# A two-layer decoder on eight cores: small loads on three semaphores, a silu that stays in PSUM, two weight rests ahead of the third norm

## The chip, the cores and the metric

One Trainium2 chip, 8 cores, each of which works on one batch row; nothing is exchanged between cores. The time is the device time of the slowest core in microseconds.

## The reference

Each row x has 100 tokens of 256 channels; the context has 361 tokens of 192 channels. Two layers follow each other, and each is three residual blocks behind a layer norm:

```
x = x + L0_attn(layernorm(x))        # 16 heads, no mask
x = x + L0_xattn(layernorm(x), ctx)  # 16 heads, context of 361
x = x + L0_ffn(layernorm(x))         # shared part of 512 hidden and 16 routed experts of 64
x = x + L1_attn(layernorm(x))        # 16 heads, causal, with biases
x = x + L1_xattn(layernorm(x), ctx)  # one head
x = x + L1_ffn(layernorm(x))         # 8 experts of 704, top 2
```

Both feed-forwards are silu(x @ gate) * (x @ up), times the routing weight of the expert, @ down. The experts are all computed and weighted with the routing weight, which is zero for those that were not chosen.

## The kernel before, in words

The program writes out one instruction stream for each engine, with semaphores between them. SP issues the loads, POOL makes small constants and weight rests, ACT (ScalarE) rounds weights, takes exponentials and silus and empties PSUM, DVE (VectorE) does norms, softmax, routing and the products of the feed-forwards, PE (TensorE) the matmuls.

**Split weights.** The products of the feed-forwards are made in fp32r with the weights in two parts: ACT writes a rounded copy (line 451), and POOL subtracts it from the raw weights (the rest, line 367). PE then does three products (lines 1218 to 1220). `rests(f, pieces)` in lines 357 to 368 is POOL's loop, one piece of 512 to 768 columns after the other. Three pieces of the second feed-forward's third chunk are subtracted by DVE instead (`weight_rest`, line 680), in the last part of the first feed-forward, and so are the first pieces of late chunks in the second feed-forward.

**The first feed-forward** has 3 chunks of 512 hidden columns; chunk 0 is the shared part, 1 and 2 are the experts. For each chunk PE makes gate and up, ACT the silu of the gate (line 546), DVE the product with up. For chunks 1 and 2 DVE first multiplies silu with the routing weights, spread over 64 columns each (line 916, into `tw`), and then with up (line 922). PE turns the result (line 1248), ACT copies it rounded (line 555), DVE makes its rest (line 938), and PE multiplies with the down weights. PE's order is gate and up of 0, of 1, turn 0, gate and up of 2, turn 1, down 0, turn 2, down 1, down 2. DVE's order is the router with chunk 0's product in it, chunk 1, rest of 0, chunk 2, rest of 1, one weight rest, rest of 2, two weight rests, and the addition to x (line 964).

**The norms.** DVE makes mean and variance (lines 650 to 654), POOL the power -0.5 (line 342, `inverse_deviation`), DVE the scaled x (line 664), PE the turn (line 1000). POOL's power stands in its queue between the weight rests, so it starts only when what is ahead of it there is done.

**The loads.** SP issues x, context and the early weights, then chunks 0 and 1 of the first feed-forward (1536 KB each), then, when the keys of the first cross-attention are split, eight copies in SBUF that stack them (`kS`, line 307), four for each half of the heads, the second four only when the first four have landed. Then come chunk 2 and twelve small loads (`l1`, lines 309 to 315), all on one semaphore: router weights, biases, and the weights of layer 1's attention and of its keys. When x is complete for the second time, the chunks of the second feed-forward follow. POOL waits for all twelve in line 396, ACT in line 610, PE in line 1274. Then POOL splits the router's weights (lines 399 and 401), PE makes the context keys of layer 1 (line 1015), and the third norm and the first feed-forward follow.

The context keys' heads 0 to 7 use the first four stacks, heads 8 to 15 the second four (line 1128).

Of the kernel before, what the change touches and what calls it, by code (L numbers as in the profile page):

```python
# [23 lines left out]
ACT = mybir.ActivationFunctionType  # L24
# [13 lines left out]
EPS = 1e-5  # L38
# [32 lines left out]
def decoder(nc, x_in, ctx_in, mask_in, ident_in, hmask_in, causal_in,  # L71
# [8 lines left out]
    with stack:  # L80
# [131 lines left out]
        centred, mv = ps[0:T, 5, 0:D], ps[0:T, 5, 510:512]  # L212


        ld = sems("ld", "x ident hmask const w0 kv0 x0 l1")
        f_in = [stack.enter_context(nc.semaphore(f"f_in{c}")) for c in range(2 * FFN[1].per_region)]
        ln = sems("ln", "stat aggr var centred rstd norm turned xT_act xT_dve")
        x_done = sems("x", "done").done
        att_names = "qk_mm q_evac v_mm v_evac k_evac staged staged_pool s_mm mx sub exp tr_mm pt_evac pv_mm rec o_done "
        att = [sems("a0", att_names), sems("a1", att_names + "bias aT_mm aT_evac wo_mm")]  # L220
# [6 lines left out]
        ff = [sems(f"f{f}", "g_mm u_mm silu tw h tr_mm hT hTl down") for f in range(2)]  # L227
        weights = [sems(f"w{f}", "rounded rounded_pool rest_pool rest_dve" if f == 0 else "rounded rest_pool rest_dve") for f in range(2)]
        result = sems("out", "stored")
        L1_LOADS = 12  # L230


        PIECES = (6, 3)
# [30 lines left out]
        def gate_bank(f, c):  # L264
            return (0, 2, 7)[c] if f == 0 else 2 * (c % 2)
# [15 lines left out]
        @block.sync  # L281
        def _(sp):
            sp.dma_start(x[:], x_in).then_inc(ld.x, 16)
            sp.dma_start(ctx[:, :, 0:S], ctx_in).then_inc(ld.kv0, 16)
            sp.dma_start(wkv0[:], wkv0_in).then_inc(ld.kv0, 16)
            for dst, src in ((wq0, wq0_in), (wo0, wo0_in)):
                sp.dma_start(dst[:], src).then_inc(ld.x0, 16)
            sp.dma_start(mask[:], mask_in.partition_broadcast(T)).then_inc(ld.x0, 16)

            def load_chunk(f, c):  # L290
                start, _, end = chunk_columns(f, c % FFN[f].per_region)
                region = raw[f][c // FFN[f].per_region % 2]
                src = (ffn0_in, ffn1_in)[f][c // FFN[f].per_region]
                sp.dma_start(region[:, start:end], src[:, start:end]).then_inc(arrival(f, c)[0], 16)

            for c in range(FFN[0].chunks - 1):
                load_chunk(0, c)

            low, high = slice(0, 64), slice(64, 128)
            for m in range(KD):  # L300
                sp.wait_ge(x0.kh, m + 1)
                sp.wait_ge(x0.kl, m + 1)
                if m > 0:
                    sp.wait_ge(x0.stacked, 64 * m)
                for g, rows, dst, src in ((2 * m, low, low, kTh), (2 * m, low, high, kTl),
                                          (2 * m + 1, high, high, kTh), (2 * m + 1, high, low, kTl)):
                    sp.dma_start(kS[dst, g, :].bitcast(F32), src[rows, m, :].bitcast(F32)).then_inc(x0.stacked, 16)  # L307
            load_chunk(0, FFN[0].chunks - 1)
            l1 = [(rT[0], r0_in), (rT[1], r1_in), (bqkx, bqkx_in), (wkvx, wkvx_in), (wqkv1, wqkv1_in), (bqk1, bqk1_in),
                  (wo1, wo1_in), (wqxT, wqxT_in)]  # L310
            for dst, src in l1:
                sp.dma_start(dst[:], src).then_inc(ld.l1, 16)  # L312
            rows = [(cb0, cb0_in), (bv1, bv1_in), (bo1, bo1_in), (bvx, bvx_in)]
            for dst, src in rows:
                sp.dma_start(dst[:], src.partition_broadcast(T)).then_inc(ld.l1, 16)
            assert len(l1) + len(rows) == L1_LOADS
            sp.wait_ge(x_done, 2)
            for c in range(FFN[1].per_region):
                load_chunk(1, c)

            used = {0: [(ff[0].u_mm, 1)], 1: [(ff[0].u_mm, 2), (ff[0].down, 1)], 2: [(ff[0].u_mm, 3), (ff[0].down, 2)],
                    3: [(ff[0].down, 3)]}
            for i in range(FFN[1].per_region):
                for sem, n in used[i]:
                    sp.wait_ge(sem, n)
                load_chunk(1, FFN[1].per_region + i)
            for c in range(RESIDENT, FFN[1].chunks):
                sp.wait_ge(ff[1].down, c - RESIDENT + 1)
                load_chunk(1, c)
            sp.wait_ge(x_done, 6)  # L330
            sp.dma_start(out, x[:]).then_inc(result.stored, 16)
            sp.wait_ge(result.stored, 16)
# [3 lines left out]
        def _(pool):  # L336
# [1 line left out]
            pool.wait_ge(pool_made.mhalf, 1)  # L338

            def inverse_deviation(n):  # L340
                pool.wait_ge(ln.var, n + 1)
                pool.tensor_tensor(rstd[:], veps[:], mhalf[:], ALU.pow).then_inc(ln.rstd, 1)  # L342

            pool.memset(V[:, :, HD:HD + 1], 1.0).then_inc(pool_made.ones, 1)
# [48 lines left out]
                                       hmask[:, heads].unsqueeze(2).broadcast_to([128, HG, T]), ALU.mult).then_inc(x0.staged_pool, 1)  # L393
            rests(0, own[0][3:9])

            pool.wait_ge(ld.l1, 16 * L1_LOADS)
            for f in range(2):
                E = FFN[f].E
                pool.tensor_copy(rhl[f][:, :, 0:E], rT[f][:]).then_inc(route[f].split, 1)
# [1 line left out]
                pool.tensor_tensor(rhl[f][:, :, E:2 * E], rT[f][:], rhl[f][:, :, 0:E].bitcast(F32), ALU.subtract) \  # L401
                    .then_inc(route[f].split, 1)
            pool.tensor_scalar(bqk1[:, 0, :], bqk1[:, 0, :], QSCALE, None, ALU.mult).then_inc(scaled.biases, 1)
            inverse_deviation(2)
            rests(0, own[0][9:])
            rests(1, own[1][:4])
            inverse_deviation(3)
            rests(1, own[1][4:6])
            stage_keys(1)

            pool.wait_ge(ln.norm, 4 * KD)
            pool.tensor_tensor(x[:], x[:], bo1[:], ALU.add).then_inc(att[1].bias, 1)
            rests(1, own[1][6:12])
# [12 lines left out]
        def _(act):  # L426
# [112 lines left out]
            def feed_forward(f):  # L539
                F, q, r = FFN[f], ff[f], route[f]  # L540

                def silu(c):
                    act.wait_ge(q.g_mm, c + 1)
                    if f == 1 and c >= 2:
                        act.wait_ge(q.h, c - 1)
                    act.activation(sg[c % len(sg)][:, 0:F.W], ps[0:T, gate_bank(f, c), 0:F.W], ACT.Silu).then_inc(q.silu, 1)  # L546

                def evac(c):
                    i = c % F.per_region
# [57 lines left out]
                act.activation(dst, ps[0:dst.shape[0], (2, 3, 0)[i], 0:S], ACT.Copy, scale=-XSCALE).then_inc(x1.m_evac, 1)  # L607

            round_weights(0, len(by_act[0]) - rounded_pieces[0] - 2)
            act.wait_ge(ld.l1, 16 * L1_LOADS)  # L610
            x1_key(0)
            round_weights(0, 1)
            feed_forward(0)
# [30 lines left out]
        def _(dve):  # L644
            def layer_norm(n, meanwhile=None):
                if n == 0:
                    dve.wait_ge(ld.x, 16)
                else:
                    dve.wait_ge(x_done, n)
                dve.bn_stats(stats[:], x[:]).then_inc(ln.stat, 1)  # L650
                dve.wait_ge(ln.stat, n + 1)
                dve.bn_aggr(mv, stats[:]).then_inc(ln.aggr, 1)
                dve.wait_ge(ln.aggr, n + 1)
                dve.tensor_scalar(veps[:], mv[:, 1:2], EPS, None, ALU.add).then_inc(ln.var, 1)  # L654
                for k in range(KD):
                    cols = slice(128 * k, 128 * k + 128)
                    dve.tensor_scalar(centred[:, cols], x[:, cols], mv[:, 0:1], None, ALU.subtract).then_inc(ln.centred, 1)
# [180 lines left out]
            def router(f, meanwhile=None):  # L838
# [19 lines left out]

                lg = lg0[:] if f == 0 else lg1[:, 0:E]
                dve.wait_ge(pool_made.marks, 6)  # L860
                if f == 0:
                    dve.memset(scores_at[0][:, E0 + 1:], 0.0).then_inc(r.pads, 1)
                    dve.memset(scores_at[0][:, E0:E0 + 1], 1e-20).then_inc(r.pads, 1)
# [39 lines left out]
            def feed_forward(f):  # L903
                F, q, r = FFN[f], ff[f], route[f]

                def gated(c):
# [7 lines left out]
                    elif f == 0:  # L914
                        e0, n_e = (c * F.W - HS0) // H0, F.W // H0
                        dve.tensor_tensor(tw[n][:].rearrange("p (e r) -> p e r", e=n_e),  # L916
                                          sg[c % len(sg)][:].rearrange("p (e r) -> p e r", e=n_e),
                                          comb[:, e0:e0 + n_e].unsqueeze(2).broadcast_to([T, n_e, H0]), ALU.mult) \
                            .then_inc(q.tw, 1)
                        dve.wait_ge(q.tw, c)  # L920
# [47 lines left out]


            layer_norm(3)  # L970
            self_attention(1)


# [17 lines left out]
        def _(pe):  # L991
# [279 lines left out]
                down(F.chunks - 2)  # L1271
                down(F.chunks - 1)

            pe.wait_ge(ld.l1, 16 * L1_LOADS)
            for m in range(KD):
                context_keys(m, 2 + m, wkvx, S).then_inc(x1.k_mm, 1)
            layer_norm(2)
            context_values(0, 4, wkvx).then_inc(x1.v_mm, 1)
            feed_forward(0)


            def query_keys(m, bank):
# [134 lines left out]
```

## Time and profile before

| | us |
|---|---|
| median of 3 runs | 163.67 (163.43 to 164.48) |
| the profiled execution | 163.8 |
| its span, core 5, the slowest | 162.0 |
| the other cores' spans (0, 1, 2, 3, 4, 6, 7) | 159.6, 157.7, 160.8, 155.8, 157.4, 160.9, 157.1 |
| busy on core 5: PE, DVE, ACT, POOL | 140.8, 92.8, 94.5, 106.1 |

The span is the time from the first to the last instruction of a core; the 1.8 us between it and the time of the execution lie outside. All times in rows count from the start of the span of the core that is read, core 5 unless another is named. PE busy is no sign of a full engine, since matmuls are pipelined. PEclk is the granted clock of TensorE as a share of 2.4 GHz; 0.50 is the lower of its two levels.

### The profile page before, as it was taken

How to read it: one execution, taken by the hardware profiler on the slowest of the kernel's cores; microseconds unless marked ns; L12 is line 12 of the kernel's file. 1: busy time of each engine (PE TensorE's matmuls, PEld its weight loads, DVE VectorE, ACT ScalarE, POOL GpSimd, SP SyncE). 2: the span in 40 equal slices, each digit the busy share in tenths (PEclk: the TensorE clock that was granted, in tenths of full speed). 3: DMA queues.
4: the chain of work that ended last, by engine and by line, in shares of the span. 5: the costliest groups of instructions: out<-in, count | busy, mean ns of one | idle time of the engine just before them, and what ended most of it. 6: DMA issues, size and time to landing. Idle time of an engine off the chain costs nothing.

```text
span 162.0 us, 2715 instructions; the slowest of 8 cores (155.8 to 162.0 us)
## 1 busy us (share of the span) xinstructions
PE 140.8 (87%) x938; PEld 112.6 (69%) x938; DVE 92.8 (57%) x231; ACT 94.5 (58%) x204; POOL 106.1 (65%) x100
## 2 busy tenths in 40 slices
PE   7199999989947998069999997899999899999992
PEld 2086786667724675069477654479999899989992
DVE  0436646998751279996667152553525478686331
ACT  2013775799970796046796457344347696895230
POOL 1306138899326999900699958199908999999900
PEclk9999999999996899758999999999999999999999
DMA  4899983368938999103990000000289999920000
GB/s 105 232 276 217 332 277 113 88 203 251 326 124 266 320 316 362 55 0 95 352 376 8 0 0 0 0 4 0 74 296 365 324 293 342 346 107 0 0 4 25
DMA packets 6429, 27.84 MB, mean 172 GB/s; under 512 B 1692, under 2 KB 3024, under 8 KB 4496
## 3 DMA queue, kind: packets, MB, share of 16 engines
q1 hardware_dynamic: 5874, 26.77, 51.0%
q10 hardware_dynamic: 542, 0.90, 2.1%
q8 instruction: 8, 0.13, 0.3%
q14 instruction: 5, 0.04, 0.1%
HBM read 26.82 MB, written 0.10 MB: 166 GB/s over the span
## 4 chain that ended last, share of the span: by engine, by line
PE 50%; DMA 23%; DVE 9%; SPq 8%; ACT 5%; issue 2%; POOL 0%; ACTq 0%; DVEq 0%
DMA w_raw<-ffn_in 9%; PE ps L1218 8%; PE ps L1219 8%; PE ps L1220 8%; DMA bvx<-bvx_in 6%; DVE tw L916 5%; DMA ident<-ident_in 4%; DMA kS<-kTl 4%; SPq L312 3%; PE ps L1042 3%; PE ps L1010 3%; PE ps L1015 3%; PE ps L1248 2%; SPq L307 2%; PE ps L1057 2%
## 5 line engine op out<-in xcount | busy, mean ns | idle before, releaser
L367 POOL TENSOR_TENSOR w_rest<-w_raw,w_rounded 128x512 fp32r<-128x512 f32 (+2 forms) x55 | 88.3, 1642 | 12.6 <-ACT w_rounded L451 12.4
L451 ACT ACTIVATE w_rounded<-w_raw 128x704 fp32r<-128x704 f32 (+2 forms) x64 | 44.6, 745 | 6.2 <-DMA w_raw<-ffn_in 6.1
L1218 PE MATMUL ps<-w_rounded,xh 128*100 128x352 f32 (+1 forms) x76 | 25.6, 336 | 0.0
L1219 PE MATMUL ps<-w_rest,xh 128*100 128x352 f32 (+1 forms) x76 | 25.4, 334 | 0.0
L1220 PE MATMUL ps<-w_rounded,xl 128*100 128x352 f32 (+1 forms) x76 | 25.3, 333 | 0.0
L1218 PE MATMUL ps<-w_rounded,hiddenTh 128*100 128x256 f32 x56 | 17.5, 312 | 0.8 <-DVE hiddenTl L938 0.8
L928 DVE SCALAR_TENSOR_TENSOR hidden<-sg,comb,ps 100x352 f32<-100x352 f32 x16 | 9.2, 578 | 13.7 <-PE ps L1220 9.8
L342 POOL TENSOR_TENSOR rstd<-veps,mhalf 100x1 f32<-100x1 f32 x6 | 3.3, 554 | 20.0 <-DVE veps L654 20.0
L1219 PE MATMUL ps<-w_rest,hiddenTh 128*100 128x256 f32 x56 | 16.3, 291 | 0.0
L1220 PE MATMUL ps<-w_rounded,hiddenTl 128*100 128x256 f32 x56 | 16.2, 289 | 0.0
L555 ACT ACTIVATE hiddenTh<-ps 128x300 fp32r<-128x300 f32 (+2 forms) x19 | 7.8, 410 | 13.3 <-PE ps L1248 13.3
L938 DVE TENSOR_TENSOR hiddenTl<-ps,hiddenTh 128x300 fp32r<-128x300 f32 (+2 forms) x19 | 8.8, 463 | 9.9 <-ACT hiddenTh L555 9.5
L680 DVE TENSOR_TENSOR w_rest<-w_raw,w_rounded 128x704 fp32r<-128x704 f32 (+1 forms) x11 | 14.2, 1301 | 0.0
L546 ACT ACTIVATE sg<-ps 100x352 f32<-100x352 f32 (+1 forms) x19 | 9.2, 482 | 8.6 <-PE ps L1220 8.6
L1248 PE MATMUL ps<-ident,hidden 100*128 100x100 f32 x56 | 8.6, 265 | 5.8 <-DVE hidden L922 5.8
L1220 PEld LDWEIGHTS ps<-w_rounded,xl 128*100 128x100 f32 x76 | 12.5, 164 | 0.8
L1219 PEld LDWEIGHTS ps<-w_rest,xh 128*100 128x100 f32 x76 | 12.5, 164 | 0.7
L1218 PEld LDWEIGHTS ps<-w_rounded,xh 128*100 128x100 f32 x76 | 12.5, 164 | 0.7
L995 PE MATMUL ps<-idle 128*128 128x512 bf16 x33 | 11.2, 455 | 1.2 <-DVE idle L746 1.2
L1248 PEld LDWEIGHTS ps<-ident,hidden 100*128 100x128 f32 x56 | 7.3, 151 | 6.7 <-DVE hidden L922 6.2
L1218 PEld LDWEIGHTS ps<-w_rounded,hiddenTh 128*100 128x100 f32 x56 | 9.7, 174 | 1.4 <-DVE hiddenTl L938 1.4
L521 ACT ACTIVATE pX<-pX,mx 100x361 f32<-100x361 f32 x16 | 9.5, 600 | 0.5 <-DVE mx L777 0.5
(181 smaller groups left out, 271.9 us busy)
## 6 DMA issues: line engine op xcount, KB each, us to landing
w_raw<-ffn_in SPq DMA_DIRECT2D x12, 1088.0 KB, 7.0
w_raw<-ffn_in SPq DMA_DIRECT2D x3, 1536.0 KB, 17.2
w_raw<-ffn_in SPq DMA_DIRECT2D x4, 960.0 KB, 7.2
wqkv<-wqkv_in ACTq DMA_DIRECT2D x1, 768.0 KB, 7.4
wqkv<-wqkv_in SPq DMA_DIRECT2D x1, 768.0 KB
wq<-wq_in SPq DMA_DIRECT2D x1, 512.0 KB
wo<-wo_in SPq DMA_DIRECT2D x1, 512.0 KB
wkv<-wkv_in SPq DMA_DIRECT2D x1, 384.0 KB, 9.7
```

The source lines that it names most:

```text
L367: pool.tensor_tensor(rest[f][s][:, cols], raw[f][s][:, cols], rounded[f][s][:, cols].bitcast(F32), ALU.subtract).then_inc(weights[f].rest_ ...
L451: act.activation(rounded[f][s][:, cols], raw[f][s][:, cols], ACT.Copy).then_inc(weights[f].rounded, 1)
L521: act.activation(pX[:, h % RING, 0:S], pX[:, h % RING, 0:S], ACT.Exp, scale=-1.0, bias=mx[:, h:h + 1], accum_out=sm[:, h:h + 1]).then_inc( ...
L546: act.activation(sg[c % len(sg)][:, 0:F.W], ps[0:T, gate_bank(f, c), 0:F.W], ACT.Silu).then_inc(q.silu, 1)
L680: dve.tensor_tensor(rest[1][s][:, cols], raw[1][s][:, cols], rounded[1][s][:, cols].bitcast(F32), ALU.subtract) \
L928: dve.scalar_tensor_tensor(h, sg[c % len(sg)][:, 0:F.W], comb[:, e:e + 1], up, ALU.mult, ALU.mult) \
L938: dve.tensor_tensor(hiddenTl[c % 2][:, 0:n, :], ps[:, turned_bank(f, c), 0:n * T].rearrange("p (b t) -> p b t", b=n), hiddenTh[c % 2][:, 0 ...
L995: pe.matmul(ps[:, bank, :], idle[:, 0:128], idle[:], start=True, stop=True)
L1218: pe.matmul(out, lh, rh, start=start, stop=False)
L1219: pe.matmul(out, lh, rl, start=False, stop=False)
L1220: return pe.matmul(out, ll, rh, start=False, stop=stop)
L1248: last = pe.transpose(ps[:, turned_bank(f, c), T * j:T * j + T], hidden[:, 128 * b:128 * b + 128], ident[0:T, 0:T])
```

## The change

It does four things.

- The twelve late loads are on three semaphores: `r` (two router weights, bias of layer 1's attention, correction bias), `xkv` (weights and bias for layer 1's context keys) and `l1` (the other six). The engines wait for the one that they need. The first two groups are issued before chunk 2, the third behind it.
- Chunk 1 of the first feed-forward is issued behind the first four stack copies, not ahead of them.
- ACT writes the silu of chunks 1 and 2 of the first feed-forward back into the PSUM bank of the gate; DVE's line 916 reads it from there. Chunk 0 is as before.
- POOL makes two weight rests of the first feed-forward before the third norm's power instead of behind it.

The norm's three semaphores for mean, variance and their sum are one, which counts to three for each norm.

```diff
-            for c in range(FFN[0].chunks - 1):
-                load_chunk(0, c)
-
+            load_chunk(0, 0)
...
+                if m == 0:
+                    load_chunk(0, 1)
+            for dst, src in ((rT[0], r0_in), (rT[1], r1_in), (bqk1, bqk1_in)):
+                sp.dma_start(dst[:], src).then_inc(ld.r, 16)
+            sp.dma_start(cb0[:], cb0_in.partition_broadcast(T)).then_inc(ld.r, 16)
+            for dst, src in ((bqkx, bqkx_in), (wkvx, wkvx_in)):
+                sp.dma_start(dst[:], src).then_inc(ld.xkv, 16)
+            load_chunk(0, 2)
+            l1 = [(wqkv1, wqkv1_in), (wo1, wo1_in), (wqxT, wqxT_in)]
...
+            rows = [(bv1, bv1_in), (bo1, bo1_in), (bvx, bvx_in)]
...
-            pool.wait_ge(ld.l1, 16 * L1_LOADS)
+            pool.wait_ge(ld.r, 16 * R_LOADS)
...
+            rests(0, own[0][9:11])
             inverse_deviation(2)
-            rests(0, own[0][9:])
+            rests(0, own[0][11:])
             rests(1, own[1][:4])
             inverse_deviation(3)
             rests(1, own[1][4:6])
             stage_keys(1)
+            pool.wait_ge(ld.l1, 16 * L1_LOADS)
             pool.wait_ge(ln.norm, 4 * KD)
...
-                    act.activation(sg[c % len(sg)][:, 0:F.W], ps[0:T, gate_bank(f, c), 0:F.W], ACT.Silu).then_inc(q.silu, 1)
+                    gate = ps[0:T, gate_bank(f, c), 0:F.W]
+                    act.activation(gate if f == 0 and c > 0 else sg[c % len(sg)][:, 0:F.W], gate, ACT.Silu).then_inc(q.silu, 1)
...
-            act.wait_ge(ld.l1, 16 * L1_LOADS)
+            act.wait_ge(ld.xkv, 16 * XKV_LOADS)
             x1_key(0)
...
+                dve.wait_ge(ld.r, 16 * R_LOADS)
...
-                                          sg[c % len(sg)][:].rearrange("p (e r) -> p e r", e=n_e),
+                                          ps[0:T, gate_bank(f, c), 0:F.W].rearrange("p (e r) -> p e r", e=n_e),
                                           comb[:, e0:e0 + n_e].unsqueeze(2).broadcast_to([T, n_e, H0]), ALU.mult) \
...
             layer_norm(3)
+            dve.wait_ge(ld.l1, 16 * L1_LOADS)
             self_attention(1)
...
-            pe.wait_ge(ld.l1, 16 * L1_LOADS)
+            pe.wait_ge(ld.xkv, 16 * XKV_LOADS)
             for m in range(KD):
                 context_keys(m, 2 + m, wkvx, S).then_inc(x1.k_mm, 1)
             layer_norm(2)
             context_values(0, 4, wkvx).then_inc(x1.v_mm, 1)
             feed_forward(0)
+            pe.wait_ge(ld.l1, 16 * L1_LOADS)
```

## Rows read from the trace of the kernel before

**Rows 1.** The cores: span and mean granted clock.
```profile
core 0: 159.6 us, clock 0.979
...
core 5: 162.0 us, clock 0.968
```

**Rows 2.** The chain of waits of core 5: start, us, what.
```profile
22.15 6.78 DMA kS<-kTl
...
31.40 0.57 SPq L294
...
61.15 8.21 DVE tw L916
```

**Rows 3.** The timeline of DVE, core 5: start, us, line, operation.
```profile
58.77 0.69 DVE L913 TENSOR_TENSOR hidden<-sg,ps 100x512 f32<-100x512 f32 x1 [0.80 <-ACT sg L546]
...
70.47 0.68 DVE L916 TENSOR_TENSOR tw<-sg,comb 100x512 f32<-100x512 f32 x1
...
75.25 1.75 DVE L680 TENSOR_TENSOR w_rest<-w_raw,w_rounded 128x704 fp32r<-128x704 f32 x2
77.09 0.42 DVE L964 TENSOR_TENSOR x<-x,ps 100x256 f32<-100x256 f32 x1
```

**Rows 4.** The timeline of POOL, core 5.
```profile
44.20 1.28 POOL L367 TENSOR_TENSOR w_rest<-w_raw,w_rounded 128x512 fp32r<-128x512 f32 x1 [2.83 <-ACT w_rounded L451]
49.74 0.21 POOL L399 CAST rhl<-rT 128x32 fp32r<-128x32 f32 x1 [4.26 <-DMA bvx<-bvx_in]
...
50.88 0.56 POOL L342 TENSOR_TENSOR rstd<-veps,mhalf 100x1 f32<-100x1 f32 x1
51.41 17.39 POOL L367 TENSOR_TENSOR w_rest<-w_raw,w_rounded 128x512 fp32r<-128x512 f32 x13
```

**Rows 5.** Stretches of core 5: busy time of each engine, clock, DMA share, GB/s.
```profile
31.40:41.00 9.60, 9.06 (x96) 6.76 (x98) 8.74 (x38) 9.59 (x34) 9.44 (x10) 1.00 0.80 224
...
49.70:54.10 4.40, 4.37 (x10) 2.59 (x11) 0.61 (x2) 1.08 (x2) 4.20 (x9) 0.61 0.99 327
55.40:64.40 9.00, 8.94 (x43) 6.19 (x42) 7.05 (x23) 8.02 (x14) 9.00 (x8) 1.00 0.99 331
...
70.10:73.60 3.50, 3.48 (x18) 3.48 (x19) 3.06 (x5) 1.87 (x3) 0.00 (x0) 0.50 0.00 0
73.60:77.10 3.50, 3.50 (x30) 3.46 (x29) 2.25 (x4) 2.86 (x5) 0.00 (x0) 0.95 0.42 117
```

**Rows 6.** The timeline of PE, core 5.
```profile
33.96 0.39 PE L1139 MATMUL ps<-kS,qmh 128*100 128x362 f32 x1
...
49.73 4.39 PE L1015 MATMUL ps<-ctx,wkvx 96*128 96x361 f32 x8 [3.21 <-DMA bvx<-bvx_in]
53.95 0.34 PE L1000 MATMUL ps<-ident,xn 100*128 100x100 f32 x2
```

**Rows 7.** The timelines of POOL and PE, core 3, at the third norm.
```profile
45.70 0.56 POOL L342 TENSOR_TENSOR rstd<-veps,mhalf 100x1 f32<-100x1 f32 x1 [1.35 <-DVE veps L654]
...
46.70 0.56 PE L1000 MATMUL ps<-ident,xn 100*128 100x100 f32 x2
```

**Rows 8.** The timelines of POOL, PE and DVE, core 0.
```profile
44.54 1.28 POOL L367 TENSOR_TENSOR w_rest<-w_raw,w_rounded 128x512 fp32r<-128x512 f32 x1 [2.79 <-ACT w_rounded L451]
...
50.54 0.34 PE L1000 MATMUL ps<-ident,xn 100*128 100x100 f32 x2
...
75.07 0.42 DVE L964 TENSOR_TENSOR x<-x,ps 100x256 f32<-100x256 f32 x1
```

**Rows 9.** The timelines of DVE and POOL, core 5, second feed-forward.
```profile
132.28 2.25 DVE L680 TENSOR_TENSOR w_rest<-w_raw,w_rounded 128x704 fp32r<-128x704 f32 x1
...
133.74 2.37 POOL L367 TENSOR_TENSOR w_rest<-w_raw,w_rounded 128x704 fp32r<-128x704 f32 x1
```

**Rows 10.** POOL's line 367 between 62 and 70: count, shortest/median/longest ns, first and last start.
```profile
L367 POOL TENSOR_TENSOR w_rest<-w_raw,w_rounded x5: 1282/1687/1736, 61.3 to 67.1; 128x704 fp32r<-128x704 f32 x3, 128x512 fp32r<-128x512 f32 x2
```

**Rows 11.** DMA issues: count, KB each, median us from issue to landing.
```profile
w_raw<-ffn_in SPq DMA_DIRECT2D x3, 1536.0 KB, 17.2
```

More of the change, by code:

```diff
@@ L212, in decoder @@
         centred, mv = ps[0:T, 5, 0:D], ps[0:T, 5, 510:512]
-        ld = sems("ld", "x ident hmask const w0 kv0 x0 l1")
+        ld = sems("ld", "x ident hmask const w0 kv0 x0 r xkv l1")
         f_in = [stack.enter_context(nc.semaphore(f"f_in{c}")) for c in range(2 * FFN[1].per_region)]
-        ln = sems("ln", "stat aggr var centred rstd norm turned xT_act xT_dve")
+        ln = sems("ln", "moments centred rstd norm turned xT_act xT_dve")
         x_done = sems("x", "done").done
@@ L229, in decoder @@
         result = sems("out", "stored")
-        L1_LOADS = 12
+        R_LOADS, XKV_LOADS, L1_LOADS = 4, 2, 6
         PIECES = (6, 3)
@@ L307, in _ @@
                     sp.dma_start(kS[dst, g, :].bitcast(F32), src[rows, m, :].bitcast(F32)).then_inc(x0.stacked, 16)
-            load_chunk(0, FFN[0].chunks - 1)
-            l1 = [(rT[0], r0_in), (rT[1], r1_in), (bqkx, bqkx_in), (wkvx, wkvx_in), (wqkv1, wqkv1_in), (bqk1, bqk1_in),
-                  (wo1, wo1_in), (wqxT, wqxT_in)]
+                if m == 0:
[7 more added lines that the diff above has]
+            l1 = [(wqkv1, wqkv1_in), (wo1, wo1_in), (wqxT, wqxT_in)]
             for dst, src in l1:
                 sp.dma_start(dst[:], src).then_inc(ld.l1, 16)
-            rows = [(cb0, cb0_in), (bv1, bv1_in), (bo1, bo1_in), (bvx, bvx_in)]
+            rows = [(bv1, bv1_in), (bo1, bo1_in), (bvx, bvx_in)]
             for dst, src in rows:
@@ L340, in inverse_deviation @@
             def inverse_deviation(n):
-                pool.wait_ge(ln.var, n + 1)
+                pool.wait_ge(ln.moments, 3 * n + 3)
                 pool.tensor_tensor(rstd[:], veps[:], mhalf[:], ALU.pow).then_inc(ln.rstd, 1)
@@ L649, in layer_norm @@
                     dve.wait_ge(x_done, n)
[L650 to L654, printed above, removed]
+                dve.bn_stats(stats[:], x[:]).then_inc(ln.moments, 1)
+                dve.wait_ge(ln.moments, 3 * n + 1)
+                dve.bn_aggr(mv, stats[:]).then_inc(ln.moments, 1)
+                dve.wait_ge(ln.moments, 3 * n + 2)
+                dve.tensor_scalar(veps[:], mv[:, 1:2], EPS, None, ALU.add).then_inc(ln.moments, 1)
                 for k in range(KD):
```

## The prediction

> **What bounds the kernel now.** I read the view of the cores first: core 5 is the slowest with 162.0 us, core 0 has 159.6 [rows 1]. The profiled execution took 163.8 us, so 1.8 us lie outside the span of core 5; the median of the runs is 163.67, 0.13 below, and the sum below is made against 163.8. Then the chain of waits of core 5. The reader should look in it for pieces far longer than the work they name. One stands out: the product tw<-sg,comb of line 916 holds the chain for 8.21 us from 61.15 [rows 2]. The same line takes 0.68 us at 70.47, and its neighbour of the same 100x512 size with one operand in PSUM 0.69 us at 58.77 [rows 3]. So about 7.5 us of the piece are no arithmetic. What ends them is seen on POOL: it runs 13 weight rests without a gap from 51.41 for 17.39 us, to 68.80 [rows 4], and line 916 ends at 69.36, 0.56 us behind the last of them. Line 916 reads sg and comb, both in SBUF; the product at 58.77 reads PSUM and SBUF and runs in the midst of the same 13 rests at its plain length. Hence the reading: a DVE product with two SBUF inputs stands still while POOL works through its rests, one with a PSUM input does not. TensorE has nothing to do meanwhile and comes back at the lower of its two levels: clock 0.50 (1.2 of 2.4 GHz) from 70.1 to 73.6, 18 instructions, against 30 in the next 3.5 us at 0.95 [rows 5].
>
> The second piece is earlier. PE idles 3.21 us, to 49.73, for bvx, the last of the twelve late loads, and then does the context keys in 4.39 us [rows 6] at a clock of 0.61 [rows 5]. POOL idles 4.26 us for the same load before it may split the router's weights, and the third norm's power (line 342) stands behind that in its queue, at 50.88 [rows 4].
>
> **The loads, the two rests and the third norm.** The r, xkv and l1 semaphores take apart what one semaphore joined. The r and xkv loads are issued before chunk 2 of the first feed-forward, near 32 us, and are needed near 46: no wait is left there. What is late next is POOL itself. On core 5 it ends the rest before the wait at 44.20 + 1.28 = 45.48; the splits and the bias take 50.88 - 49.74 = 1.14; the two rests moved in front of the power take 2 x 1.28 = 2.56; the power 0.56. So rstd is there at 49.74 instead of 51.44 [rows 4]. Moving the two rests past the power in POOL's queue thus delays the norm by 2.56 us against what the loads alone would give, and DVE's scaling of x and PE's turn stand behind it. PE meanwhile does the keys straight after the attention, from 49.73 - 3.21 = 46.52, in 4.39 x 0.61 = 2.7 us at the full clock: done at 49.2, no bound. From rstd's end to PE's turn take 0.44 from core 3 (45.70 + 0.56 to 46.70 [rows 7]): the turn starts at 50.18, before at 53.95 [rows 6]. Gain here 3.8 us.
>
> Not every core has it. On core 0 POOL ends its rest at 44.54 + 1.28, plus the same 1.14, 2.56, 0.56 and 0.44 gives 50.52, before 50.54 [rows 8]: nothing. On core 3 POOL waited 1.35 us for the variance before its power at 45.70 [rows 7], so it was free at 44.35; two rests bring the power to 46.91, 1.2 us later. That core is not the slowest.
>
> The wait on r in DVE's router holds all of its steps, that on xkv ScalarE's first key; both loads are long there. That on l1 now stands before POOL's bias addition, DVE's second attention and PE's second half, more than 10 us after its last load. The one semaphore of the norm's moments changes no order. Cost nothing.
>
> **The silu in PSUM.** Line 916 then reads PSUM and SBUF; I price it by the product at 58.77, 0.69, not by 8.21, since that ran among the same rests. ScalarE's write of PSUM instead of SBUF I take as equal (bounds 0.2 us either way: below 0.69, the DVE length for this size, there is little to lose). Working forward on core 5: gate and up of three chunks took from 55.40 to 64.40 at clock 1.00 [rows 5], so they run from 51.7 to 60.6; line 916 at 61.15 - 3.8 = 57.4 and the product behind it are done at 58.8, before PE asks for them. Turn (4), down (12), turn (4), down (12) follow at 3.5/30 = 0.117 us each to 64.3; the last down (12) ends at 65.7 if its operand is there.
>
> What is late next is again DVE against POOL. DVE's own three weight rests (line 680) have two SBUF inputs and took 0.88 each with POOL idle (1.75 for two [rows 3]). Now POOL's remaining 11 rests last 17.39 - 2.56 = 14.8, from 49.7 to 64.5, and the first line 680 comes at about 62.2 (PE's turn at 61.0, ScalarE's copy and rounding), into them. In the second feed-forward the same line, under the same kind of rests, waits for one: 132.28 to 134.53, 0.79 behind the POOL start at 133.74, which is itself stretched to 2.37 [rows 9]. By that it gets in near 62.8, ends 63.6, and hiddenTl is there at 64.2, in time for PE. The other two meet POOL's last rest, pushed to 65.25, and end near 66.95. So x is added at 67.0 instead of 77.09 [rows 3]: 10.1 us on core 5.
>
> The Trainium skill (SBUF — State Buffer, section Who interferes with whom) says that a DVE instruction with two SBUF inputs and a GpSimd instruction that reads SBUF exclude each other, the second to issue waiting until the first finishes. Line 680 agrees; line 916 does not, as five rests began after it and went ahead [rows 10]. By the rule alone the sum stays as it is here; by line 916 it is the first rival.
>
> Core 0 by the same lengths: turn to addition takes 67.0 - 50.18 = 16.8 instead of 75.07 - 50.54 = 24.5 [rows 8]: 7.7 us earlier, 159.6 - 7.7 = 151.9. Core 5: 162.0 - 10.1 = 151.9. What lies behind the addition keeps its length: nothing of it is touched, and POOL is free from about 65.3.
>
> **The stacks and chunk 1.** Chunk 1 moves behind the four stack copies of the first half. They were issued last at 22.15 and landed 6.78 later behind two chunks [rows 2]; with one chunk ahead they land sooner, for which I count nothing, as core 5's first head follows them at once or waits for its queries (bound: a us or so on cores where these loads end the wait). Chunk 1 goes out near 22.8 and the second four copies now queue behind it. 1.57 MB at the 224 GB/s of 31.4 to 41.0 [rows 5] are 7.0 us: it lands near 31 to 32, the copies near 33. Head 8 is scored at 33.96 [rows 6]: about 1 us of cover. If it is gone, each us late is a us lost. Chunk 2 goes out at about 32.3, before at 31.40 [rows 2], and ScalarE needs it past 43: covered.
>
> **Sum.** The slowest core ends near 151.9 to 152.2, 9.9 us less than 162.0: 163.8 - 9.9 = **153.9 us**. Its own range, with line 680 free (one us less) or later by a rest: 152.8 to 155.5.
>
> **Rivals.**
> 1. Line 680 takes over the fate of line 916 and stands until POOL's last rest. For it: line 916 on this very stage; against: every line 680 in the second feed-forward. First one done at 65.3, hiddenTl 65.9, two more 67.6, addition 67.65: 0.7 more, **154.6**. Chance 0.14.
> 2. The second stacks land 1 to 3 us after head 8 wants them, on the cores with the slow loads, which are the slowest anyway. For it: two chunks held the first copies for 6.78 us; against: half as much lies ahead of them now. 153.9 + 2 = **155.9**, to 157. Chance 0.15.
> 3. The change does not do what it says: the product with a PSUM input still stands behind POOL. Then it ends 0.56 behind the rests, at 65.1 instead of 69.36, and core 5 gains 4.2, core 0 less than 2: **159.6**. Against it the product at 58.77. Chance 0.05.
> 4. Slower: the second stacks are held as long as the worst loads of this trace. The 1536 KB loads took 17.2 us at the median [rows 11]: 22.8 + 17.2 = 40.0, and copies behind it 6.78 more, 46.8, 12.8 us after head 8; PE's lower clock after that costs some 1.4 (30 against 18 instructions in 3.5 us). **168**. It decides against the change from a landing at 43.9 on (33.96 + 9.9). Against it: that median is of loads queued at the start with all others. Chance 0.02.
> 5. Line 680 never meets POOL: 1 us less, **152.8**. Chance 0.05.
>
> **Numbers.** The forecast has 0.59. Range 152.5 to 157.0, which leaves out rivals 3 and 4 and little else. About 1% is what a measurement of this kernel can tell from no change; all but rival 4 are faster by more: faster 0.97, same 0.01, slower 0.02.
>
> **What would show it.** Right: line 916 at about 0.7 us twice; no idle PE between the last up product and the first turn that follows; clock near 1.00 through both feed-forward halves; context keys at about 2.7 us, with no DMA ahead of them; rstd of the third norm right behind two rests; line 680 at 1.3 to 2.3 us under POOL. Wrong: line 916 above 2 us; line 680 above 2.5 us; PE waiting for kS at head 8; ScalarE waiting for chunk 0 of the second feed-forward, which would delay silu; or POOL late at the fourth norm.

## The result, and the profile after

| | median (range), us | ratio to the kernel before, 95% interval |
|---|---|---|
| before | 163.67 (163.43 to 164.48) | |
| changed | 156.22 (155.69 to 157.58) | 0.955 [0.948, 0.962] |
| changed, again on another chip | 155.95 (155.22 to 158.26) | 0.949 [0.944, 0.955] |

Where a range below reaches far above its median (173.44, 169.0), the cores of one die ran in that execution at a granted clock of 0.80 to 0.85; the ratios leave such executions out.

The change makes the kernel 4.5 to 5.1% faster. The forecast was 153.9; 156.2 lies inside the range, 2.3 us above it. The profiled execution of the changed kernel took 155.69 us; its view of the cores has, for each, the span and the mean granted clock:

```profile
core 0: 153.5 us, clock 0.989
...
core 5: 152.1 us, clock 0.989
core 6: 153.9 us, clock 0.978
```

Core 5, the slowest before with 162.0 [rows 1], ends within 0.2 us of the 151.9 forecast for it, but by luck: its first stack copy was issued 2.1 us earlier than in the trace before (18.20 against 20.34), and DVE's standing rest, below, took as much back. Core 0 ends 1.6 us later than its 151.9, and the end is set by core 6. The timeline of core 5, DVE first, then POOL, then PE (start, duration, engine, line, operation; in brackets the idle time ahead and what ended it; "x11" is a row of 11 without a gap):

```profile
55.18 0.69 DVE L924 TENSOR_TENSOR tw<-ps,comb 100x512 f32<-100x512 f32 x1 [0.17 <-ACT ps L553]
57.61 0.69 DVE L924 TENSOR_TENSOR tw<-ps,comb 100x512 f32<-100x512 f32 x1 [0.53 <-ACT ps L553]
59.95 3.19 DVE L687 TENSOR_TENSOR w_rest<-w_raw,w_rounded 128x704 fp32r<-128x704 f32 x1
63.07 0.56 DVE L946 TENSOR_TENSOR hiddenTl<-ps,hiddenTh 128x400 fp32r<-128x400 f32 x1
63.55 1.74 DVE L687 TENSOR_TENSOR w_rest<-w_raw,w_rounded 128x704 fp32r<-128x704 f32 x2
65.92 0.42 DVE L972 TENSOR_TENSOR x<-x,ps 100x256 f32<-100x256 f32 x1 [0.62 <-PE ps L1229]
...
46.85 0.56 POOL L346 TENSOR_TENSOR rstd<-veps,mhalf 100x1 f32<-100x1 f32 x1
47.38 15.02 POOL L371 TENSOR_TENSOR w_rest<-w_raw,w_rounded 128x512 fp32r<-128x512 f32 x11
...
63.68 0.36 PE L1227 MATMUL ps<-w_rounded,hiddenTh 128*100 128x256 f32 x1 [1.80 <-DVE hiddenTl L946]
65.68 2.51 PE L1295 MATMUL ps<-kX,wqxT 128*128 128x361 f32 x4
```

The old line 916 is now line 924 and takes 0.69 us in the midst of POOL's rests, where it took 8.21 [rows 2]. What stands still in its place is DVE's own rest, the old line 680 and new line 687: 3.19 us instead of 0.88, from 59.95 to 63.14. POOL's eleven rests end at 62.40. PE idles 1.80 us for `hiddenTl`, which DVE makes behind the standing instruction, and then works at a lower clock. In the stretches of the same core (length; busy time of PE, PEld, DVE, ACT, POOL, each with its number of instructions; clock; DMA share; GB/s) it is 0.76 and 0.68 behind that wait, 1.00 on both sides:

```profile
55.00:63.00 8.00, 6.88 (x50) 5.75 (x47) 6.88 (x8) 6.77 (x12) 7.39 (x5) 1.00 0.90 270
63.00:66.00 3.00, 2.32 (x13) 2.32 (x14) 2.38 (x5) 1.57 (x3) 0.00 (x0) 0.76 0.95 322
66.00:69.00 3.00, 3.00 (x7) 0.94 (x7) 2.25 (x8) 0.48 (x1) 1.70 (x2) 0.68 0.95 371
69.00:72.00 3.00, 3.00 (x22) 2.15 (x20) 1.27 (x3) 2.24 (x6) 2.26 (x2) 1.00 0.85 325
```

The chain of waits of core 6, which ends last (start, duration, what; "issue" is time for which no releaser shows):

```profile
47.70 10.63 DMA w_raw<-ffn_in
58.35 0.79 ACT w_rounded L457
59.74 0.70 DVE tw L924
...
63.40 2.11 issue
65.51 0.57 DVE hiddenTl L946
67.77 1.22 PE ps L1295 x4
...
71.18 1.97 PE ps L1019 x16
```

The 2.11 us are line 687 standing here too. The piece ahead is a load of the second feed-forward, for which ScalarE waits 0.82 us with the silu behind it; the forecast had named that as a sign against it. Nothing of it is left at the fourth norm: from gate product to turn core 6 took 18.27 us, and core 3, where ScalarE waited for no load, 18.29.

Cut into five stages, the traces say more than any one core does. The marks are starts of instructions: SP's first stack copy, PE's first gate product of the first feed-forward, its turn of the fourth norm (the two products of line 1009 that follow the addition), its logits of the second feed-forward; the last mark is the end of the second addition to x. Each entry is the mean over eight cores, with the lowest and the highest core in brackets; "before" and "changed" have a second trace each, from the experiments below.

| stage, us | before | before again | changed | changed again |
|---|---|---|---|---|
| span start to first stack copy | 19.3 (18.1–20.7) | 20.6 (19.2–22.4) | 19.3 (16.9–21.1) | 19.6 (18.4–21.1) |
| to first gate product | 32.5 (30.2–37.8) | 31.1 (30.2–34.4) | 31.4 (31.3–31.8) | 31.5 (31.3–31.7) |
| to fourth norm's turn | 24.9 (21.8–26.3) | 26.0 (24.4–26.6) | 18.9 (18.2–19.9) | 18.5 (18.3–19.9) |
| to the second logits | 27.4 | 27.4 | 27.4 | 27.4 |
| to the second addition | 52.5 (51.9–53.2) | 53.9 (52.6–55.7) | 53.3 (52.2–54.2) | 53.2 (52.2–53.9) |

The third stage gains 6.8 us on the mean of the two traces (25.5 to 18.7), the second 0.3, and the last two nothing: 7.1 together, beside 7.45 between the medians. The start differs by 0.5, less than between the two traces of the kernel before (1.3).

### The profile page after: what moved, and what is told of

Its sections match the earlier page's. It is cut to its first block, busy times and chain, and to the rows that moved or that the text cites. A ratio compares the mean times of both kernels' runs of the same rounds, so it can differ in the third digit from the quotient of the medians.

```text
span 153.9 us, 2714 instructions; the slowest of 8 cores (151.0 to 153.9 us)
## 1 busy us (share of the span) xinstructions
PE 138.3 (90%) x934; PEld 110.7 (72%) x938; DVE 85.4 (55%) x231; ACT 94.6 (61%) x204; POOL 106.1 (69%) x100
## 4 chain that ended last, share of the span: by engine, by line
PE 59%; DMA 21%; DVE 9%; issue 4%; ACT 3%; POOL 0%; ACTq 0%; SPq 0%; DVEq 0%
DMA w_raw<-ffn_in 17%; PE ps L1227 8%; PE ps L1228 7%; PE ps L1229 7%; DMA ident<-ident_in 4%; PE ps L1051 4%; PE ps L1019 4%; PE ps L1066 3%; PE ps L1165 3%; PE ps L1059 2%; PE ps L1004 2%; PE ps L1185 2%; PE ps L1295 2%; PE ps L1009 2%; PE ps L1257 2%
## 5 line engine op out<-in xcount | busy, mean ns | idle before, releaser
L1227 PE MATMUL ps<-w_rounded,xh 128*100 128x352 f32 (+1 forms) x76 | 25.6, 336 | 0.0
L1227 PE MATMUL ps<-w_rounded,hiddenTh 128*100 128x256 f32 x56 | 17.0, 303 | 3.1 <-DVE hiddenTl L946 3.1
L1228 PE MATMUL ps<-w_rest,hiddenTh 128*100 128x256 f32 x56 | 15.8, 281 | 0.0
L1229 PE MATMUL ps<-w_rounded,hiddenTl 128*100 128x256 f32 x56 | 15.6, 279 | 0.0
L553 ACT ACTIVATE sg<-ps 100x352 f32<-100x352 f32 (+1 forms) x17 | 8.0, 468 | 7.9 <-PE ps L1229 7.9
L1227 PEld LDWEIGHTS ps<-w_rounded,hiddenTh 128*100 128x100 f32 x56 | 9.2, 164 | 4.0 <-DVE hiddenTl L946 3.9
L1004 PE MATMUL ps<-idle 128*128 128x512 bf16 x29 | 9.7, 451 | 1.3 <-DVE idle L753 1.2
L1228 PEld LDWEIGHTS ps<-w_rest,hiddenTh 128*100 128x100 f32 x56 | 9.3, 166 | 0.0
L1229 PEld LDWEIGHTS ps<-w_rounded,hiddenTl 128*100 128x100 f32 x56 | 9.2, 165 | 0.0
```

Of the source, the lines that this page charges most:

```text
L553: act.activation(gate if f == 0 and c > 0 else sg[c % len(sg)][:, 0:F.W], gate, ACT.Silu).then_inc(q.silu, 1)
L1004: pe.matmul(ps[:, bank, :], idle[:, 0:128], idle[:], start=True, stop=True)
L1227: pe.matmul(out, lh, rh, start=start, stop=False)
L1228: pe.matmul(out, lh, rl, start=False, stop=False)
L1229: return pe.matmul(out, ll, rh, start=False, stop=stop)
```

## The experiments

The diffs are shortened; all edits are of the changed kernel unless another is named.

**Each part alone or left out.** First the silu in PSUM alone, as an edit of the kernel before. What the loads and the place of chunk 1 give by themselves was not tried.

```diff
-act.activation(sg[c % len(sg)][:, 0:F.W], gate, ACT.Silu)
+act.activation(gate if f == 0 and c > 0 else sg[c % len(sg)][:, 0:F.W], gate, ACT.Silu)
-sg[c % len(sg)][:]            # input of the product tw
+ps[0:T, gate_bank(f, c), 0:F.W]
```

> The kernel before with the silu of chunks 1 and 2 of the first feed-forward in PSUM, and nothing else of the change. Theory A (on this stage a DVE product with two SBUF inputs stands until POOL's whole run of rests has ended): line 916 falls to 0.7 us, but POOL's run of 13 rests still ends some 15.2 us after the third norm's power, the first of DVE's own rests meets it and stands until its end, and the addition to x comes 4.8 us earlier than in the kernel before: 158.9 us. Theory B (it stands for one POOL instruction only, as in the second feed-forward): the first own rest takes at most 2.5 us, the addition comes 5.8 us earlier: 157.9. Theory C (the gain is from the loads): no more than 1 us faster than 163.7.

Measured: 160.58 us (159.68 to 161.64), ratio 0.975 [0.965, 0.984]. Core 0's timeline:

```profile
56.90 0.69 DVE L917 TENSOR_TENSOR tw<-ps,comb 100x512 f32<-100x512 f32 x1
59.25 5.59 DVE L681 TENSOR_TENSOR w_rest<-w_raw,w_rounded 128x704 fp32r<-128x704 f32 x1
64.77 0.56 DVE L939 TENSOR_TENSOR hiddenTl<-ps,hiddenTh 128x400 fp32r<-128x400 f32 x1
...
46.64 17.46 POOL L367 TENSOR_TENSOR w_rest<-w_raw,w_rounded 128x512 fp32r<-128x512 f32 x13
```

The product is free, and the rest behind it stands 5.59 us, to 0.74 behind the end of POOL's thirteen (64.10). The stall moves one instruction on, as theory A says; the third stage is 21.7 us. The time lies above A's 158.9.

Then the changed kernel with the silu back in SBUF, for both lines of the diff above:

> The changed kernel with the silu of chunks 1 and 2 back in SBUF: the loads, the chunk order and the two rests are left. Theory A: line 916 comes some 5.7 us after the first gate product and stands until POOL's 11 rests end, some 13 us after it, so 7 to 8 us long; the addition comes 21 us after the first gate product instead of 16.3 to 16.8: 156.2 + 4.7 = 161 us. Theory B: line 916 stands for one rest, 2.5 us, which the gate and up products cover: 156.2 to 157. Theory C (the gain is from the loads): 156.2.

Measured: 161.9 us (161.02 to 163.15), ratio 0.984 [0.976, 0.992]. The product is held again, on core 0 to 0.55 us behind the end of POOL's eleven rests:

```profile
55.16 7.65 DVE L923 TENSOR_TENSOR tw<-sg,comb 100x512 f32<-100x512 f32 x1 [0.17 <-ACT sg L552]
...
47.35 14.91 POOL L371 TENSOR_TENSOR w_rest<-w_raw,w_rounded 128x512 fp32r<-128x512 f32 x11
```

Then the changed kernel with the two weight rests back behind the third norm's power:

```diff
-rests(0, own[0][9:11])
 inverse_deviation(2)
-rests(0, own[0][11:])
+rests(0, own[0][9:])
```

> The changed kernel with the two weight rests behind the third norm's power again. The norm and the first gate product come 1.1 us earlier after the stack copies, since the variance and the context keys then bound them. POOL's run has 13 rests again and ends 1.25 us later. Theory A: DVE's first own rest stands until that end, the addition comes 1.25 us later than in the changed kernel, and PE falls to its lower clock on more cores: 157.4 to 158 us. Theory B: the addition comes 1.1 us earlier: 155.1.

Measured: 160.06 us (158.45 to 173.44), ratio 0.965 [0.956, 0.975]. The norm comes 0.7 us earlier (second stage 30.7), but POOL's run behind it has thirteen rests again, and DVE's first rest, line 687's counterpart, stands 5.05 us on core 0; the third stage is 22.4 us. The time lies above the expected 157.4 to 158. So the two rests moved ahead are worth about 3 us between them (30.7 + 22.4 against 31.4 + 18.7). The forecast had them as a price for the norm of 2.56 us.

**Where DVE's first rest stands.** The changed kernel with that rest behind `hiddenTl` of chunk 2, so that PE waits for nothing behind it:

```diff
-for c, j in DVE_STAGE2[:1]:
-    weight_rest(c, j)
 turned_rest(2)
-for c, j in DVE_STAGE2[1:]:
+for c, j in DVE_STAGE2:
     weight_rest(c, j)
```

> The changed kernel with DVE's first own weight rest moved behind the rest of the last turned hidden block, so that PE's last down products no longer wait for it. Theory A: PE's last down products start without the 1.8 us wait that three cores show and PE keeps its clock; the three own rests still stand until POOL's run ends and then hold the addition, which comes 0.5 to 1.0 us earlier; behind it the turn of the fourth norm comes 0.5 us earlier on five cores and 2.1 us on the three that fell to the lower clock: about 155.2 us. Theory B or a wait elsewhere: no difference, 156.2.

Measured: 157.53 us (155.94 to 158.11), ratio 0.958 [0.951, 0.965]. The third stage is 17.6 us on seven cores: PE no longer waits. It is 18.5 on core 6, where the clock was 0.50 from 50 to 53, at the gate products. On core 5 ScalarE waited 1.09 us for a load ahead of its silu, and the stage is 17.6 us all the same. The total doesn't show the gain of 0.8 to 1.2 us, nor the expected 155.2. The second feed-forward of the slowest core took 56.3 in the profiled execution, more than in any trace of before or changed.

**What holds DVE out.** Two edits of the kernel with the silu in SBUF, where the stall is longest. One puts a POOL instruction that reads nothing behind each of the eleven rests, the other lets POOL wait there for the rest just made:

```diff
...
+if pauses: pool.memset(pause[:, i:i + 1], 0.0).then_inc(scaled.pause, 1)
...
+if drained: pool.wait_ge(weights[f].rest_pool, own[f].index((c, j)) + 1)
```

> The kernel of e2_silu_in_sbuf with a memset of one column on POOL, which reads nothing, behind each of the 11 rests of its run. Theory P (DVE is kept out because the next rest follows at once, and an instruction of POOL that reads nothing lets it in): line 916 takes at most 2.5 us instead of 6 to 7.7, the addition comes about 5 us earlier, 157 us. Theory Q (DVE is kept out for the whole stretch of POOL's work, whatever stands in it): as e2_silu_in_sbuf, 161.9.

> The kernel of e2_silu_in_sbuf, where POOL waits behind each of the 11 rests until that rest itself is written. Theory P' (the next rest is taken up before the last has ended, and that keeps DVE out; a wait for the end lets it in): line 916 takes at most 2.5 us, 157 us, less the cost of the waits on POOL's run. Theory Q: as e2_silu_in_sbuf, 161.9 or up to 1 us more, as POOL's run grows.

Measured: 162.82 us (161.57 to 165.37) with the writes, 158.13 (157.8 to 169.0) with the waits, ratios 0.991 [0.986, 0.995] and 0.963 [0.959, 0.968]. Core 0 with the writes:

```profile
55.75 0.11 POOL L376 MEMSET pause<- 100x1 f32 x1
55.80 1.31 POOL L372 TENSOR_TENSOR w_rest<-w_raw,w_rounded 128x512 fp32r<-128x512 f32 x1
57.04 0.11 POOL L376 MEMSET pause<- 100x1 f32 x1
...
55.95 7.98 DVE L927 TENSOR_TENSOR tw<-sg,comb 100x512 f32<-100x512 f32 x1 [0.18 <-ACT sg L556]
```

Core 5 with the waits:

```profile
55.45 0.85 DVE L925 TENSOR_TENSOR tw<-sg,comb 100x512 f32<-100x512 f32 x1 [0.17 <-ACT sg L554]
57.91 1.88 DVE L925 TENSOR_TENSOR tw<-sg,comb 100x512 f32<-100x512 f32 x1 [0.40 <-ACT sg L554]
```

The product stands through the writes (5.9 to 8.0 us by core) and for one rest at most where POOL waits for its own (0.69 to 2.08 us over both products and all cores).

The same question in the second feed-forward, where the forecast had seen line 680 wait for one rest only: one more DVE sum there, its result unused, while POOL has seven rests of inputs that were ready long before.

```diff
 gated(c)
+if c == 0: dve.tensor_tensor(tw[0][:, 0:D], bv1[:], bvx[:], ALU.add).then_inc(q.tw, 1)
```

> The changed kernel with one more DVE sum of two SBUF tensors (100x256, result not used) behind the first product of the second feed-forward, where POOL works through seven rests of 128x768 whose inputs have been there for long (12.06 us without a gap). It takes about 0.4 us with POOL idle. Theory L (a run of rests whose inputs all lie ready shuts DVE out to its end, whatever the stage; line 687 of the second feed-forward gets in after one rest because POOL there waits for ScalarE between its rests): it stands 5 to 7 us, to the end of the seven rests. Theory M (something of the first feed-forward alone shuts DVE out): it stands at most 2.3 us.

Measured: 163.88 us (one run). Core 0:

```profile
100.92 6.66 DVE L967 TENSOR_TENSOR tw<-bv,bvx 100x256 f32<-100x256 f32 x1
107.50 0.57 DVE L936 SCALAR_TENSOR_TENSOR hidden<-sg,comb,ps 100x352 f32<-100x352 f32 x1
...
95.33 11.97 POOL L371 TENSOR_TENSOR w_rest<-w_raw,w_rounded 128x768 fp32r<-128x768 f32 x7
```

It stands to 107.58, 0.28 behind the last of the seven (107.30), and so on all eight cores. As theory L has it, this is no matter of the stage. L's reason why line 687 gets in there, POOL's waits for ScalarE, is not tested by this run.

**Less for DVE to make.** The changed kernel beside a version in which POOL makes those three rests of DVE too, and one rest stands ahead of the norm's power instead of two:

```diff
-DVE_STAGE2 = [(2, 0), (2, 1), (2, 2)]
+DVE_STAGE2 = []
-rests(0, own[0][9:11])
+rests(0, own[0][9:10])
 inverse_deviation(2)
-rests(0, own[0][11:])
+rests(0, own[0][10:])
...
-rests(1, own[1][12:14])
+rests(1, own[1][12:16])
 inverse_deviation(5)
-rests(1, own[1][14:])
+rests(1, own[1][16:])
```

> The changed kernel itself, beside the others of this batch on the same chip: 155.5 to 157.5 us by all theories.

> The changed kernel with two edits: DVE's three weight rests of the first feed-forward go to POOL (two of them fill POOL's wait ahead of the sixth norm), and one rest instead of two stands ahead of the third norm's power. Theory A (a DVE product with two SBUF inputs stands until POOL's run of rests has ended): nothing of DVE meets POOL's run any more; from the first gate product to the fourth norm's turn 16.2 us instead of 18.3 to 19.9, and the first gate product comes 1.1 us earlier after the stack copies: 3.1 to 4.8 us less up to the second feed-forward, of which POOL's run may give back up to 1 us at the fourth norm: 152.5 to 153.5 us. Rival (PE's own work bounds that stage, the rests cost nothing): 155 to 156.

Measured on the same chip: 155.95 us for the changed kernel and 154.12 (153.24 to 155.47) for this version, ratio 0.938 [0.932, 0.944]. Its median beats both kernels, and its interval lies below that of the changed kernel in the same comparison, which begins at 0.9436 where this one ends at 0.9435. The time lies above the expected 152.5 to 153.5. Core 6:

```profile
46.69 16.31 POOL L371 TENSOR_TENSOR w_rest<-w_raw,w_rounded 128x512 fp32r<-128x512 f32 x12
...
60.38 0.57 DVE L946 TENSOR_TENSOR hiddenTl<-ps,hiddenTh 128x400 fp32r<-128x400 f32 x1 [0.81 <-ACT hiddenTh L562]
62.71 0.42 DVE L972 TENSOR_TENSOR x<-x,ps 100x256 f32<-100x256 f32 x1 [1.75 <-PE ps L1229]
```

DVE now waits for PE, not PE for DVE; second and third stage are 30.3 and 16.9 us, 2.8 less together than in the changed kernel beside it (31.5 and 18.5), where 3.1 to 4.8 were expected. Part of the difference is a load: the third stage is 16.3 us on four cores and 17.2 to 17.8 on cores 1, 2, 4 and 7, where ScalarE waited 2.1 to 2.5 us for the second feed-forward's first load. Cores 5 and 6, which waited 0.8 and 0.9 us for it, are among the four.

The other way, own waits of POOL in the changed kernel:

> The changed kernel, in which POOL waits for the end of each of its 11 rests behind the third norm's power before it takes up the next. Theory A (the rule of step 3 is missing one condition: DVE gets in behind a rest only where POOL has not taken up the next one yet): the first line 687 of the first feed-forward stands at most 2.2 us instead of 1.55 to 3.19, hiddenTl is in time on all cores, the fourth norm's turn begins 17.6 to 18.4 us behind the first gate product on those that showed 19.9. The 11 waits cost POOL some 0.1 to 0.3 us each, so that the two later lines 687 meet POOL's rests longer: time 155 to 156.5, no clear gain. Theory B (a starved line 687 has nothing to do with taking up the next rest early): 1.5 to 3.2 us as before, and 156 to 159.

Measured: 158.29 us (158.22 to 159.21), ratio 0.962 [0.956, 0.968], above theory A's 155 to 156.5. Core 0:

```profile
63.46 0.88 DVE L689 TENSOR_TENSOR w_rest<-w_raw,w_rounded 128x704 fp32r<-128x704 f32 x1
64.36 0.58 DVE L948 TENSOR_TENSOR hiddenTl<-ps,hiddenTh 128x400 fp32r<-128x400 f32 x1
64.86 3.76 DVE L689 TENSOR_TENSOR w_rest<-w_raw,w_rounded 128x704 fp32r<-128x704 f32 x2
...
50.46 17.34 POOL L371 TENSOR_TENSOR w_rest<-w_raw,w_rounded 128x512 fp32r<-128x512 f32 x11
...
70.96 0.56 PE L1011 MATMUL ps<-ident,xn 100*128 100x100 f32 x2 [1.76 <-DVE xn L673]
71.92 3.63 PE L1021 MATMUL ps<-xnT,wqkv 128*128 128x100 f32 x16
```

The first rest gets in (0.88 to 1.25 us over the cores), as theory A says. But the eleven rests now last 17.34 us instead of 15.02: half of that are the ten borders (0.08 us idle where two rests overlapped by 0.04), half two rests that waited for DVE. The next two of DVE take 3.76 instead of 1.74, and DVE's addition of x stands behind them. PE idles 1.76 us, and line 1021 takes 3.63 us at a clock of 0.57 (72 to 76), against 1.97 in the changed kernel's chain of waits. The third stage is as before (18.4), the fourth 28.4 instead of 27.4.

**What is chance, and what the stacks do.** The kernel before, unchanged:

> The kernel before, unchanged, for a second trace. Open: from the logits of the second feed-forward to its last addition the first trace of the kernel before shows 52.5 us (mean of eight cores), those of the changed kernel 53.3 and 53.2, of its variants 52.8 to 53.7. Theory Q (the change costs this: loads of the cores stand closer together): again 52.3 to 52.7. Theory R (single profiles scatter by as much, since the loads of the eight cores meet differently each time): 52.8 to 53.5, and so the 1.3 us that the forecast missed there on the slowest core are no part of the change. The time: 163.7 within 0.5.

Measured: 164.58 us (163.53 to 166.03), ratio 0.999 [0.995, 1.003]. The second feed-forward took 53.9 us on the mean, 52.6 to 55.7: theory R. The slowest core is another one, core 7, with core 3 behind it:

```profile
core 3: 162.8 us, clock 0.969
...
core 5: 162.3 us, clock 0.968
...
core 7: 163.0 us, clock 0.957
```

The late loads cost these two little: they took 30.3 and 30.2 us in the second stage, where the least is 30.2. Core 5 is third.

Last, the faster version with chunk 1's load behind all eight stack copies:

```diff
-    if m == 0:
-        load_chunk(0, 1)
+load_chunk(0, 1)
```

> The kernel that gave 154.1 (POOL does chunk 2's rests too, one rest ahead of the third norm's power), with chunk 1 of the first feed-forward issued behind all eight stack copies instead of between them. Theory A (the second stacks are late behind chunk 1 where DMA is slow, 0.4 to 1.1 us at head 8 on some cores): head 8 comes 4.66 us behind head 0 on all cores, time 153.5 to 154. Theory B (that is too small to show, and chunk 1's rounding comes late instead, so that POOL waits for ScalarE on all cores ahead of the third norm): 154 to 155.5.

Measured: 162.3 us (161.1 to 162.96), ratio 0.984 [0.975, 0.993]. Head 8 comes 4.65 to 4.67 us behind head 0 on all cores, so chunk 1 did hold the second stacks; but the price is elsewhere and far above both theories. On all eight cores ScalarE waits for the second feed-forward's first load, with the silu behind it in its queue, for 2.2 to 8.6 us; in the version without this edit the longest such wait is 2.5. Core 1:

```profile
60.55 0.79 ACT L456 ACTIVATE w_rounded<-w_raw 128x704 fp32r<-128x704 f32 x1 [8.55 <-DMA w_raw<-ffn_in]
61.36 1.28 ACT L552 ACT_TABLE_LOAD   x1
62.65 0.60 ACT L552 ACTIVATE sg<-ps 100x512 f32<-100x512 f32 x1
```

The third stage is 21.3 us on the mean, 25.6 on that core. It was not tried which load ahead of that one would have to go.

## Why the prediction was right, and where not

**Line 916: right.** 0.69 us on every core. The silu costs no more in PSUM than in SBUF (0.58 against 0.60 us).

**Loads and third norm: right on the core that they were worked out for, and worth little elsewhere.** From the first stack copy to the first gate product the forecast has 31.4 us on core 5 (51.7 less the copy's 20.3); six cores took 31.27 to 31.30. The context keys take 2.6 us, as forecast 2.7. But the 3.8 us were one core's: before, that stage is 30.2 to 37.8 us by core, depending on when the loads land, and in the second trace the slowest core had 30.3. With the two rests ahead of the power no core is below 31.27. The mean gain is 0.3.

**Stacks: mostly right, mild rival 2 on some cores.** On cores 1, 2 and 4 of the changed kernel head 8 was 1.1, 0.9 and 0.4 us late; core 1:

```profile
34.79 0.41 PE L1148 MATMUL ps<-kS,qmh 128*100 128x362 f32 x1 [0.88 <-DMA kS<-kTl]
```

On cores 1 and 2 about 0.5 us of it is left at the gate product (31.8 instead of 31.3).

**Line 680: wrong; this was rival 1, at a chance of 0.14.** The forecast let it in behind one rest, by what it does in the second feed-forward. On every core it stood until 0.75 us behind the end of POOL's last rest, 1.55 to 3.19 us; on core 5 it passed the border between two rests at 60.7. The rival's price, 0.7, was about right where TensorE kept its clock behind that (18.2 to 18.3 instead of 17.7 us from gate product to turn). On cores 0, 5 and 7 it was 2.2: there the clock fell to 0.50 behind PE's wait, and line 1295 takes 2.51 us on core 5. The forecast had not priced this. The wait alone does not bring it: core 3 waited as long and kept the clock, at 18.29 us for the stage.

```profile
64.06 0.37 PE L1227 MATMUL ps<-w_rounded,hiddenTh 128*100 128x256 f32 x1 [1.80 <-DVE hiddenTl L946]
65.55 1.38 PE L1295 MATMUL ps<-kX,wqxT 128*128 128x361 f32 x4
...
66.00:69.00 3.00, 3.00 (x12) 0.87 (x10) 2.34 (x9) 0.97 (x3) 1.88 (x2) 1.00 0.99 351
```

Which of the two happens behind such a wait was not found. In the second trace of the changed kernel the clock fell on one of the seven cores that waited 1.6 to 1.8 us.

The Trainium skill (SBUF — State Buffer, section Who interferes with whom) has the loser blocked for one instruction of the other. That agrees with line 680 in most of the second feed-forward. It differs from the sum that stood 6.66 us there and from line 916, and the measurement decides: the loser can wait for a whole run. The same page of the Trainium skill (section SBUF: two separate sides) gives as the reason against sharing that there are "deep queues that would have to be drained". No run here shows such a queue, but two are in keeping with it: where POOL waited for its own rest, the product took 2.08 us at most; with a write between the rests it took 5.9 and more.

What the traces show of the condition, over eleven of them (all but the three with writes or waits between the rests): 521 times a DVE instruction with two SBUF inputs was issued during a rest, at least 0.1 us ahead of its end, and another rest followed without a gap. In 456 it got in between the two, in 65 not. Of the inputs of the next three rests, that of the third divides them best. In 64 of the 65 ScalarE had finished rounding it no later than 0.14 us after the running rest began, in the last one 0.83 us after. Of the 456 it was later than 0.8 us in 454; the other two got in with it at 0.35 and 0.47. By the input of the next rest the kinds overlap: it had been ready for more than 1 us in all 65 and in 173 of the 456. So POOL may have some rests taken up ahead, with DVE getting in only when it runs short of them. This is a count, and not shown: all 456 are rests made by DVE in the second feed-forward, and of the 65 only the eight extra sums are, so the two kinds differ in more than this input. A run that changes only the readiness of that third input was not tried.

**Everything behind the addition keeps its length: right to the second logits, 27.4 us, and an error behind them.** The second feed-forward takes 51.9 to 55.7 us in one and the same kernel. Which core is slowest is decided mostly there and by the start (16.9 to 22.4 us to the first stack copy), so in four executions of the changed kernel it was core 6, 3, 2 and 2. The forecast took one execution's slowest core, with its 52.7, and gave it that core's own gain.

**The signs.** Three that the forecast had named for being wrong came: line 687 above 2.5 us, PE waiting for `kS` at head 8 (0.2 to 0.9 us on three cores), ScalarE waiting for the second feed-forward's first load (0.8 to 1.4 us on cores 1, 2, 4 and 6). One that it had named for being right, a clock near 1.00 through both halves of the feed-forward, failed on cores 0, 5 and 7, and on core 4, where it was 0.50 from 53 to 56.

**The sum.** In the profiled execution core 6 ends 2.0 us above the 151.9 forecast: start +0.3 (20.67 against 20.34), to the gate -0.1, line 687 +0.6, second feed-forward +1.3 (54.05 against 52.75), behind it -0.1. The sum had taken 9.9 for core 5's 10.1, which leaves 1.8, and the median lies 0.5 above this execution: 2.3. Core 5's own end, 152.1, came out by two errors that cancel, the start at -2.1 and line 687 at +2.2. So one step, line 680, was wrong in kind and cost 0.6 to 2.2 us by core; the larger part of the miss is that the gain of the slowest core in one trace stood for the gain of the time. The mean over the cores of the two traces, 7.1, is near what the medians show.

## What to carry to other kernels

Where a time is set by the slowest of several cores, cut all their spans at the same marks and forecast from the means and their scatter, not from the core that happened to be last. An instruction that stalls behind another engine's run hands its stall to the next one of its kind: list all of them in the stage, and take the work off the stalled engine, as the version at 154.1 us does, rather than one operand of it. Before a row from another stage is used as a price, look for what differs there; here, for one, the other engine's inputs came later.

## What was not expected of the hardware

- A DVE instruction with two SBUF inputs can wait to the end of a whole run of POOL's reads, not of one: 7.65 us through the last five of eleven rests, 6.66 us for a sum of 100x256.
- A POOL write of one column between the rests leaves it shut out (7.98 us); where POOL waits for its own last rest, it takes 2.08 us at most, and each border between two rests grows by 0.12 us.
- One 1536 KB load issued four copies later cost some 8 us (162.3 against 154.1, in two comparisons): ScalarE waited 2.2 to 8.6 us, by core, for a load that SP issues further down its list.
